# Shared part beside the routing instead of in the mixing stage; experts' slot numbers loaded once per block, TensorE unrolled

## What was changed

Of the shared part's 16 hidden chunks four stay in the mixing stage, one on each of tiles 8 to 11; the other twelve, and all 16 tiles of the second product, go to the routing stage, in between its own small products. Their operands stay in the experts' weight slots (`w_hi`, `w_lo`), which aren't yet in use. The shared rows are added in HBM to the residual rows, by an indirect DMA that adds. The choice of experts moves from the end of the mixing stage to the start of the routing stage. In the mixing stage the bias is added to x ahead of time by GpSimd, the product with Wout has two PSUM banks, and all loops are unrolled. The table's operands have two buffers, not three. In the experts stage TensorE's loop is unrolled, and each slot number is loaded once, one block ahead.

```diff
+HT, WS1, XT = 0, 1, 3
+HIDDEN = {8: 0, 9: 1, 10: 2, 11: 3}
...
+def hidden(pe, share, at, h_ps, w_hi, w_lo):
+
+    b, m = at // MS, at % MS
+    wait(pe, share["relu_done"], at - 1)
+    ws, tokens = slice(m * P, (m + 1) * P), slice(b * SEQ, (b + 1) * SEQ)
+    for k in range(KD):
+        ws1_hi, ws1_lo = (w[:, WS1, k * SHARED:(k + 1) * SHARED][:, ws] for w in (w_hi, w_lo))
+        xT_hi, xT_lo = (w[:, XT + k, tokens] for w in (w_hi, w_lo))
+        pe.matmul(h_ps[m % 2][:], ws1_hi, xT_lo, start=(k == 0), stop=False)
+        pe.matmul(h_ps[m % 2][:], ws1_lo, xT_hi, start=False, stop=False)
+        last = pe.matmul(h_ps[m % 2][:], ws1_hi, xT_hi, start=False, stop=(k == KD - 1))
+    last.then_inc(share["h_done"], 1)
+
+
+def hidden_relu(act, share, at, h_ps, relu):
+
+    act.wait_ge(share["h_done"], at + 1)
+    wait(act, share["square_done"], at - 1)
+    act.activation(relu[at % 2][:], h_ps[at % 2][:], ACT.Relu).then_inc(share["relu_done"], 1)
+
+
+def hidden_square(pool, share, at, relu, squared):
+
+    pool.wait_ge(share["relu_done"], at + 1)
+    wait(pool, share["h_low"], at - 1)
+    pool.tensor_tensor(squared[at % 2][:], relu[at % 2][:], relu[at % 2][:], ALU.mult).then_inc(share["square_done"], 1)
+
+
+def hidden_high(act, share, at, squared, w_hi):
+
+    b, m = at // MS, at % MS
+    act.wait_ge(share["square_done"], at + 1)
+    wait(act, share["s_done"], TILES * b)
+    act.copy(w_hi[:, HT, m * SEQ:(m + 1) * SEQ], squared[at % 2][:]).then_inc(share["h_high"], 1)
+
+
+def hidden_low(dve, share, at, squared, w_hi, w_lo):
+
+    m = at % MS
+    dve.wait_ge(share["h_high"], at + 1)
+    dve.tensor_tensor(w_lo[:, HT, m * SEQ:(m + 1) * SEQ], squared[at % 2][:], f32(w_hi[:, HT, m * SEQ:(m + 1) * SEQ]), ALU.subtract) \
+        .then_inc(share["h_low"], 1)
...
-        HIDDEN = {0: (0,), 1: (1, 2), 2: (3,), 3: ()}
...
+                def add_bias(t):
+                    i = t % 2
+                    pool.wait_ge(x_in[i], 16 * (t // 2 + 1))
+                    wait(pool, s["x1_done"], t - 1)
+                    pool.tensor_tensor(x_bias[i][:], x_in_sb[i][:], bias_rows[:], ALU.add).then_inc(s["x_biased"], 1)
+
+                pool.wait_ge(s["bias_done"], 1)
+                for t in range(2):
+                    add_bias(t)
+                for t in range(NT):
+                    pool.wait_ge(s["y_done"], t + 1)
+                    pool.dma_start(sums_scr[1][t * P:(t + 1) * P, :], zeros[:]).then_inc(s["rows_cleared"], 16)
+                    if t + 2 < NT:
+                        add_bias(t + 2)
+                    if t in HIDDEN:
+                        hidden_square(pool, share, HIDDEN[t], relu, squared)
...
-                    dve.tensor_tensor(y_bias[:], y_ps[:], bout_rows[:], ALU.add).then_inc(s["y_biased"], 1)
-                    dve.wait_ge(s["y_biased"], t + 1)
-                    dve.wait_ge(x_in[i], 16 * (u + 1))
-                    dve.scalar_tensor_tensor(row, y_bias[:], tanh_x[:], x_in_sb[i][:], ALU.mult, ALU.add).then_inc(s["x1_done"], 1)
-                    if earlier:
...
+                    dve.wait_ge(s["x_biased"], t + 1)
+                    wait(dve, x1_out[i], 16 * (t // 2))
+                    dve.scalar_tensor_tensor(x1[i][:], y_ps[i][:], tanh_x[:], x_bias[i][:], ALU.mult, ALU.add).then_inc(s["x1_done"], 1)
+                    if t > 0:
...
-                        if not tiles and c in (1, 2):
-                            choose(c)
-                        if before and c == 3:
-                            for j in range(TILES):
-                                at = TILES * (b - 1) + j
-                                dve.wait_ge(s["s_done"], at + 1)
-                                row = x1[:, bass.ds(at, 1), :].rearrange("p o d -> p (o d)")
-                                dve.scalar_tensor_tensor(row, s_ps[j % 2][:], tanh_ffn[:], row, ALU.mult, ALU.add).then_inc(s["s_added"], 1)
...
+                for t in range(NT):
+                    i = t % 2
+                    pe.wait_ge(s["a_low"], t + 1)
+                    if t + 1 < NT:
+                        turn_a_tile(t + 1)
+                    wait(pe, s["x1_done"], t - 1)
...
+                    last.then_inc(s["y_done"], 1)
+                    if t > 0:
+                        turn_x_tile(t - 1)
+                    if t % TILES == 1 and t > TILES:
+                        turn_logits(t // TILES - 1)
+                    if t in HIDDEN:
+                        hidden(pe, share, HIDDEN[t], h_ps, w_hi, w_lo)
+                    if t % TILES == 0 and t > 0:
+                        logits(t // TILES - 1)
+                turn_x_tile(NT - 1)
+                logits(BATCH - 1)
+                turn_logits(BATCH - 1)
...
+                def add_rows(at):
+                    pool.wait_ge(share["s_kept"], at + 1)
+                    pool.indirect_dma_start(out=sums_scr[0], out_offset=bass.IndirectOffsetOnAxis(ap=rows_i[:, at:at + 1], axis=0),
+                                            in_=s_sb[at % 2][:], in_offset=None, compute_op=ALU.add).then_inc(s_out[at % 2], 16)
...
+                def keep_s(at):
+                    act.wait_ge(share["s_done"], at + 1)
+                    wait(act, s_out[at % 2], 16 * (at // 2))
+                    act.activation(s_sb[at % 2][:], s_ps[at % 2][:], ACT.Copy, scale=tanh_ffn[:]).then_inc(share["s_kept"], 1)
...
+                def second(at):
+                    tokens = slice(at % TILES * P, (at % TILES + 1) * P)
+                    pe.wait_ge(share["h_low"], MS * (at // TILES + 1))
+                    wait(pe, share["s_kept"], at - 1)
+                    for m in range(MS):
+                        hT_hi, hT_lo = (w[:, HT, m * SEQ:(m + 1) * SEQ][:, tokens] for w in (w_hi, w_lo))
+                        ws2_hi, ws2_lo = (w[:, WS1 + 1, m * DIM:(m + 1) * DIM] for w in (w_hi, w_lo))
+                        pe.matmul(s_ps[at % 2][:], hT_lo, ws2_hi, start=(m == 0), stop=False)
+                        pe.matmul(s_ps[at % 2][:], hT_hi, ws2_lo, start=False, stop=False)
+                        last = pe.matmul(s_ps[at % 2][:], hT_hi, ws2_hi, start=False, stop=(m == MS - 1))
+                    last.then_inc(share["s_done"], 1)
+
+                def table(t):
+                    pe.wait_ge(row_spread, t + 1)
+                    for k in range(TOP):
+                        product = pe.matmul(table_ps[:, 0:BLOCKS], at_row[t % 2][:, k, :], at_block[t % 2][:, k, :],
+                                            start=(t == 0 and k == 0), stop=(t == NT - 1 and k == TOP - 1))
+                    product.then_inc(tabled, 1)
+
+                first(4)
+                first(5)
+                for at in range(0, 4):
+                    second(at)
+                first(6)
+                pe.wait_ge(consts, 3)
+                pe.wait_ge(chosen_done, 1)
+                pe.matmul(flat(total_ps), ones[:], flat(chosen), start=True, stop=True).then_inc(counted, 1)
+                pe.matmul(flat(rank_ps), before_mask[:], flat(chosen), start=True, stop=True).then_inc(counted, 1)
+                for at in range(7, 10):
+                    first(at)
+                for at in range(4, 8):
+                    second(at)
+                pe.wait_ge(own_done, 1)
+                pe.matmul(lead_ps, ones[square, square], lead_own[:], start=True, stop=True).then_inc(own_spread, 1)
+                first(10)
+                pe.wait_ge(own_done, 2)
+                pe.matmul(starts_ps, ones[square, :], starts_own[:], start=True, stop=True).then_inc(own_spread, 1)
+                pe.matmul(expert_ps, own_number[:], rank_on[:], start=True, stop=True).then_inc(own_spread, 1)
+                for at in range(11, 14):
+                    first(at)
+                second(8)
+                second(9)
+                pe.wait_ge(slot_done, 1)
+                pe.transpose(slot_ps, slot_at[:], ident[:])
+                pe.transpose(expert_of_ps, expert_of[:], ident[:]).then_inc(slot_turned, 1)
+                table(0)
+                second(10)
+                table(1)
+                second(11)
+                table(2)
+                first(14)
+                table(3)
+                first(15)
+                table(4)
+                for n in range(4):
+                    second(12 + n)
+                    table(5 + n)
+                for t in range(9, NT):
+                    table(t)
...
+                dve.wait_ge(exp_done, 1)
+                then(dve.tensor_scalar_add(score[:], score[:], 1.0))
+                then(dve.reciprocal(score[:], score[:]))
...
+                dve.tensor_scalar(chosen[:], left[:, :, 0:EXPERTS], 0.0, None, ALU.is_lt).then_inc(chosen_done, 1)
+                dve.wait_ge(chosen_done, 1)
...
+                low(4, 5)
...
-                    if t >= 3:
-                        dve.wait_ge(tabled, t - 2)
+                    if t >= 2:
+                        dve.wait_ge(tabled, t - 1)
                     for k in range(TOP):
```

(173 more changed lines are left out.)

477 lines of the change are left out of this document (180 added, 297 removed).

## The computation

```python
x = x + tanh(g_xattn) * (attention(layernorm(x), ctx) @ Wout + bout)      # 32 heads, rotary positions
xf = layernorm(x)
s = sigmoid(xf @ Wr.T + br)                                               # 32 experts in 8 groups of 4
# the 4 groups with the best sums of their two best scores; in them the 6 best experts of each token
w = s[chosen] / sum(s[chosen]) * 2.5
moe = sum over chosen e of w[e] * square(relu(xf @ W1[e].T)) @ W2[e].T    # W1 256x512, W2 512x256
shared = square(relu(xf @ Ws1.T)) @ Ws2.T                                 # Ws1, Ws2 512x512
out = x + tanh(g_ffn) * (shared + moe)
```

## Baseline

| stretch, us | stage | PE busy | DVE busy | PEclk | DMA | GB/s |
|---|---|---|---|---|---|---|
| 660 to 680 | mixing, its weights | 16.05 | 11.40 | 0.72 | 0.38 | 114 |
| 720 to 740 | mixing, tiles | 18.72 | 12.42 | 1.00 | 0.43 | 150 |
| 780 to 800 | mixing, tiles | 18.27 | 10.88 | 1.00 | 0.19 | 66 |
| 820 to 840 | mixing, last tiles and after | 17.77 | 4.57 | 1.00 | 0.07 | 27 |
| 840 to 860 | mixing, choice of experts | 7.95 | 19.41 | 0.66 | 0.00 | 0 |
| 880 to 900 | routing | 1.95 | 17.34 | 0.57 | 0.07 | 18 |
| 900 to 920 | routing, table | 7.39 | 20.00 | 0.50 | 0.25 | 88 |
| 920 to 940 | routing, table | 5.75 | 19.26 | 0.50 | 0.08 | 18 |

### Profiler output for the unedited kernel

How to read it: one execution, slowest core, us unless ns; L and a number is a source line. 1 busy time by engine, 2 the same in 40 slices (tenths; PEclk the granted TensorE clock), 3 DMA queues, 4 the chain that set the end, 5 groups by cost and what they waited for, 6 DMA issues and landing times. The chain is left out here.

```text
span 1445.6 us, 27109 instructions
## 1 busy us (share of the span) xinstructions
PE 1255.9 (87%) x7424; PEld 879.0 (61%) x7425; DVE 958.5 (66%) x1870; ACT 715.2 (49%) x1282; POOL 545.2 (38%) x468
## 2 busy tenths in 40 slices
PE   4999799999999999977899952389999999999960
PEld 3787344444444444425777740278888888888860
DVE  5875567777777777725655566956766777676633
ACT  3332167777777777762212210055555565565520
POOL 1333212212222122202111111057777777787750
PEclk9999569999999999997999985589999999999985
DMA  5777859888989898725333211088899989879519
GB/s 196 199 202 208 215 147 237 205 219 215 238 209 219 219 233 207 182 91 189 117 127 121 81 30 62 26 226 194 202 205 200 202 202 212 169 189 197 92 20 348
DMA packets 190989, 254.85 MB, mean 176 GB/s; under 512 B 45720, under 2 KB 113304, under 8 KB 186816
## 3 DMA queue, kind: packets, MB, share of 16 engines
q1 hardware_dynamic: 155936, 184.70, 46.7%
q0 software_dynamic: 32672, 65.08, 21.4%
q10 hardware_dynamic: 2304, 4.20, 0.8%
HBM read 160.79 MB, written 109.84 MB: 187 GB/s over the span
## 5 line engine op out<-in xcount | busy, mean ns | idle before, releaser
L674 DVE TENSOR_REDUCE a_tops<-a_top_ps 128x1 f32<-128x512 f32 x512 | 329.6, 686 | 129.5 <-PE a_top_ps L735 129.5
L628 ACT ACTIVATE a_probs<-a_logit_ps 128x1024 f32<-128x1024 f32 x256 | 257.6, 1024 | 71.9 <-PE a_logit_ps L745 70.7
L1553 POOL DMA_INDIRECT sums_scr<-e_y,row_token x128 | 208.0, 1625 | 67.3 <-issue 28.1
L735 PE MATMUL a_top_ps<-k_op,q_op 48*128 48x512 f32 x512 | 188.1, 523 | 3.1 <-DVE a_tops L674 3.1
L598 POOL TENSOR_TENSOR a_less_hi<-a_minus,a_one 4x512 fp32r<-4x512 f32 x32 | 33.0, 1032 | 360.6 <-ACT a_minus L634 360.6
L1630 PE MATMUL e_h_ps<-w_hi,e_xT_lo 128*128 x512 | 148.7, 290 | 3.7 <-DVE e_xT_lo L1593 2.2
L735 PEld LDWEIGHTS a_top_ps<-k_op,q_op 48*128 48x128 f32 x512 | 79.5, 192 | 118.5 <-DVE a_tops L674 79.4
L1549 POOL DMA_INDIRECT xg<-xn_scr,row_token x120 | 132.8, 1107 | 44.6 <-issue 28.5
L1632 PE MATMUL e_h_ps<-w_lo,e_xT_hi 128*128 x512 | 145.5, 284 | 0.0
L1631 PE MATMUL e_h_ps<-w_hi,e_xT_hi 128*128 x512 | 145.4, 284 | 0.0
L1606 DVE TENSOR_SCALAR e_y<-e_y_ps,xg 128x512 f32<-128x512 f32 x128 | 96.1, 751 | 70.4 <-issue 58.2
(11 more groups left out here) (307 smaller groups left out, 2470.1 us busy)
## 6 DMA issues: line engine op xcount, KB each, us to landing
wt_scr<-a_w_turned SPq DMA_DIRECT2D x32, 1024.0 KB, 4.2
w_raw<-wt_scr SPq DMA_DIRECT2D x128, 256.0 KB, 4.7
w_raw<-in_L_ffn_W SPq DMA_DIRECT2D x32, 512.0 KB, 4.6
a_w_raw<-in_L_ffn_W SPq DMA_DIRECT2D x32, 512.0 KB, 4.7
q_op<-qT_scr SPq DMA_DIRECT2D x192, 64.0 KB, 4.4
k_op<-kT_scr SPq DMA_DIRECT2D x192, 64.0 KB, 4.6
sums_scr<-m_zeros POOLq DMA_DIRECT2D x18, 256.0 KB, 2.3
p_x<-in_x SPq DMA_DIRECT2D x4, 1024.0 KB, 12.1
```

What stands on the lines that cost most here:

```text
L628: act.activation(probs[s % 2][:, 2 * slot:2 * slot + 2, :].rearrange("p j q -> p (j q)"), logit_ps[slot][:], ACT.Exp, scale=1.0 / math.sqr ...
L674: dve.reduce_max(tops[i][:, head, c:c + 1], top_ps[odd][:], AX.X).then_inc(top_found, 1)
L735: pe.matmul(top_ps[odd][:], q_op[i][rows, pair, c * P:(c + 1) * P], k_op[i][rows, pair, :], start=True, stop=True).then_inc(top_scored, 1)
L1553: pool.indirect_dma_start(out=sums_scr[b % 2], out_offset=bass.IndirectOffsetOnAxis(ap=row_token[:, b:b + 1], axis=0), in_=y[b % DEEP][:], ...
```

## On the chip

Run time went down by 3.0%.

The kernel after takes 1401.75 us (median of 4 runs, 1395.57 to 1406.79), the one before 1446.51 us (median of 4, the three above and one more): a ratio of 0.9696, with a 95% interval of 0.9671 to 0.9721. That is 44.8 us less. The profiled execution has a span of 1400.0 us at a mean granted clock of 0.941, against 1445.6 us at 0.922.

What follows compares the result with a forecast made beforehand. TensorE was taken to limit the mixing stage and to be busy 415 of 420 us in the experts. Loop -45, tail -32, routing +43 and experts -8 sum to -42 us: 1404 us, range 1382 to 1425.

Steps and rivals of the forecast that it cites:

- the tail: Mixing stage's end, from about 825 us to routing's first VectorE instruction: shrinks from 49 to about 17 us, -32.
- the experts: Experts stage: a slot load beside the transposes costs perhaps 0.06 to 0.12 us; over 128 blocks, -8 us.
- the routing stage: Routing stage: gets longer through choice of experts, twelve low parts and VectorE's waits for TensorE, +43 us.
- the tile loop: Mixing stage: with 336 shared matmuls gone, about 6.2 us a tile, 100 us instead of 145, -45.
- The feared outcome: Experts: straight-line TensorE code starves for instructions, loses 0.45 us per block, about 1465 us; slower, chance 0.05.

## Afterwards

### Why the prediction was right, and where it was not

The forecast was 1404 us, made of four terms; 1401.75 us was measured. The sum came out 42 us below before, where 45 were measured, but that closeness is partly luck: the tail gave 16 us more than forecast, the experts 6 us less, the routing stage cost 3 us more, and another 3 us lie in the stretch ahead of the tile loop, which differs by more than that between traces of the same code.

- **The main cause: the shared part left the mixing stage, which it had slowed, for a stage where TensorE stood mostly idle.** With the shared part left out of the kernel before altogether, the kernel took 1382.81 us, 64.7 us less than the 1447.52 us beside it; so the shared part cost 64.7 us where it stood. The full change keeps that work, and with it the kernel takes 1401.75 us. The mixing stage's tile loop and its tail (from the last residual to the routing stage) give 44.4 + 47.6 = 92.0 us; 23.2 us of this is mainly the choice of experts, which only moved, and the routing stage takes 45.6 us.
- **The tile loop: right.** The prediction took the pace of the loop's first stretch, about 6.2 us a tile, as the coming pace, and took 45 us off. The loop fell from 137.9 to 93.5 us, by 44.4 us, which is 6.2 us for each of the 15 steps between its marks. Without the shared part but with the old bias add, single PSUM bank and loops it took 98.8 us; with the new loop and only the old bias and bank, 99.1 us. So about 39 of the 44 us are the shared work and 5 the other edits.
- **The tail: right in kind, mis-sized.** The term was 49 to 17 us, -32, with the tail begun at about 825 us. Measured from the last residual, at 811.05 us, the tail went from 62.8 to 15.2 us: -47.6. So what was to be left of it was nearly right, 17 us for 15.2, and what was there before was taken 14 us too short. Those 14 us had been counted as loop, but they were shared work too, the second product of the third batch, whose last result VectorE took at 821.98 us. With the shared part left out alone the tail is 38.4 us; the other 23.2 us went with the choice of experts and the stage's other edits, which no run parts.
- **The routing stage: right in sum.** +43 was forecast, +45.6 measured (61.0 to 106.6 us). With eleven of twelve of its shared matmuls left out it took 93.2 us, so VectorE's waits for TensorE's matmuls were 13.4 us, and 32.2 us its own added work (it is busy 86.4 us there, and was busy 54.2 us). The prediction had counted 26 us of own work and 17 us of waits, so the two parts missed by 6 and 4 us in opposite directions.
- **The experts: the step that failed.** In each block 0.38 us lie between the start of four transposes and the first output product. The prediction took a part of this, "perhaps 0.06 to 0.12 us" a block, as the cost of loading a weight slot's number there, and took 8 us off. Two things were wrong. The new code takes only one of a block's two loads away, the one ahead of the hidden product; the other still stands in that interval, which is 0.38 us as before. And where TensorE has work queued such a load adds nothing that shows: in the last steps of the kernel after, where only two transposes stand ahead of the output product, the interval is 0.14 us with a load in it and 0.14 us without. A steady block takes 3.40 us in both kernels. The new experts code alone, in the kernel before, gave 1447.71 us against 1447.52; with the scatters' addition left out of both, 1431.23 against 1433.87 us. So this part brings about 2 to 3 us at best. Which half of it does, the unrolling or the single load, wasn't tried.
- **The feared outcome did not come.** Unrolled code that starves for instructions, at 0.45 us a block, was to give 1465 us; no run shows that figure. The unrolled experts code alone took 1447.71 us, and in it TensorE's idle time on issue ahead of the hidden product was 1.3 us, against 16.9 us in the kernel before.

### What to carry to other kernels

When a stage is held by one engine and another stage leaves that engine idle, price the move by both: what the first stage's pace is without the work (a stretch of the same trace where it isn't yet there tells it), and what the receiving engine's queue does to the small products that the second stage's critical chain waits for. Here 64.7 us in one place became some 24 us in the other, as an estimate (1401.75 - 1382.81 = 18.9 us over the kernel without the work, and the 5 us of the loop's other edits). An interval that repeats in every block isn't yet the cost of the instruction that stands in it: look for a step of the same trace where that instruction is missing, and check that the change takes it away.

### What the runs showed of the hardware

**VectorE beside GpSimd.** Some VectorE instructions took up to several times their length while a GpSimd `tensor_tensor` ran. Timeline of the kernel after:

```profile
832.38 1.04 POOL L827 TENSOR_TENSOR hidden_rows<-hidden_rows 128x512 f32<-128x512 f32 x1 [2.46 <-ACT hidden_rows L820]
832.85 0.63 DVE L1542 TENSOR_SCALAR r_slot_f<-r_place 128x96 f32<-128x96 f32 x1
...
835.10 1.04 POOL L827 TENSOR_TENSOR hidden_rows<-hidden_rows 128x512 f32<-128x512 f32 x1 [1.68 <-ACT hidden_rows L820]
835.56 1.12 DVE L842 TENSOR_TENSOR w_lo<-hidden_rows,w_hi 128x512 fp32r<-128x512 f32 x1 [0.74 <-ACT w_hi L835]
...
853.86 1.30 POOL L827 TENSOR_TENSOR hidden_rows<-hidden_rows 128x512 f32<-128x512 f32 x1
854.00 3.21 DVE L1570 TENSOR_SCALAR r_at_block<-r_number_h,r_block,r_token 128x128 f16<-128x128 f16 x6
```

`r_slot_f` took 0.63 us; before, with no GpSimd work beside it, 0.21 us. It ended at 833.48, right after GpSimd did at 833.42. The 96 instructions that write `at_block` have a mean of 345 ns against 306 ns, 3 us in all, and 349 ns with most shared matmuls left out, so it isn't TensorE that slows them. A few make up most of this: the median is 313 ns against 306 and the longest 1.2 us, and six that began with a GpSimd `tensor_tensor` at 854 us took 3.21 us together, where six mostly took 1.4 us; with most shared matmuls left out, the six beside two such instructions took 3.33 us. No run leaves GpSimd's work out, so the cause is read from the overlap. The Trainium skill, "GPSIMD Engine Reference", section "Specifications", says that GpSimd's SBUF interfaces are shared with VectorE, with contention against VectorE instructions that have two SBUF inputs or run in a 2-port mode. `w_lo` has two SBUF inputs and agrees: 1.12 us beside GpSimd, where its median is 0.69 us. `r_slot_f` and `at_block` have one tensor as input, and whether they run in a 2-port mode isn't shown here.

**TensorE's clock.** In the routing stage the granted clock was 0.53 before, when TensorE was busy 18.9 of 62 us, and 0.91 after, when it was busy 90.9 of 108 us; with eleven of twelve shared matmuls left out it was 0.53 again, with 33.9 of 94 us busy. After the last shared product it fell back to 0.50, the lower of the two levels (1.2 of 2.4 GHz). The moved work thus ran mostly at the upper level.

**Adding scatters.** Writing in place of adding, with the same instructions, took 10 us off the kernel by the medians (ratio 0.9938) and 14 us by the traces (510.8 to 496.6 us in the experts and after), although TensorE was busy 415 of 420 us in the kernel before. The quickest block takes 3.40 us in the kernel before, the mean one 3.49 us (first to last hidden product over the blocks); with plain writing the mean is 3.39 us, a difference that a busy share doesn't show. The DMA engines were busy 86% at 187 GB/s with the addition, and 66% at 192 GB/s without.
